# First attention of an audio tower on one core: twelve blocks of scores shifted on VectorE, transposes grouped by blocks, minima by pieces of 16 columns

## The chip, the cores and the metric

The kernel runs on one core of a Trainium2 chip. The metric is the time of one launch on the device in microseconds. Before the change the median of three runs is 1062.6 us (1061.24 to 1066.25).

## The reference, cut to what matters

The whole is a small audio tower: a patch embedding, an attention with a distance effect, a slice attention, a windowed attention and a mixture of eight experts. It has 16 sequences of 255 tokens (padded to 256), width 64. The change touches the first attention alone. With 8 heads of 8 columns, for each sequence and head, the reference does this:

```python
scores = jnp.einsum('bhqd,bhkd->bhqk', q, k) / jnp.sqrt(jnp.float32(dk))
mask = jnp.tril(jnp.ones((s, s), bool))
p_ = jax.nn.softmax(jnp.where(mask, scores, -1e+32), axis=-1) * mask
distcum = jnp.cumsum(p_, axis=-1)
disttotal = p_.sum(-1, keepdims=True)
pos = jnp.abs(idx[:, None] - idx[None, :]).astype(jnp.float32)
dist = jnp.sqrt(jnp.clip((disttotal - distcum) * pos, 0.0))
total_effect = jnp.clip(jnp.exp(dist * gamma), 1e-05, 100000.0)
scores = jnp.where(mask, scores * total_effect, -1e+32)
p = jax.nn.softmax(scores, axis=-1)
out = jnp.einsum('bhqk,bhkd->bhqd', p, v)
```

So there are two softmaxes with a running sum between them. The kernel keeps negated scores, so that the largest score is a minimum: the first minima (`top1`) belong to the first softmax, the second minima (`top2`) to the second.

## The kernel before, in words

The queries of one sequence are cut into 16 blocks of 16 queries. With 8 heads a block fills the 128 partitions, and block j needs only the keys up to its own, 16 (j + 1) columns. The 16 blocks lie packed in 2176 columns (`PACKED`), a long block beside a short one. TensorE makes the scores of a sequence in five groups of blocks (`BANKS`), which take turns in two banks of its memory; the groups have 512, 512, 512, 496 and 144 columns.

The stage runs over the 16 sequences b in a software pipeline (`pipeline`, with two turns ahead and two behind). Each engine has a function `step`, whose order is the order of its work. In turn b:

- VectorE does `scaled_scores(b-1)` (effects times scores into `Z`, L893, and the second minima, one reduction for each block, L898), `masked_scores(b+1)` (mask and first minima out of the banks, L867), `shifted_scores(b-1)` (subtract the second minimum for blocks 0 to 7, into `S2`, L906), `running_sums(b+1)` (the scan over 2176 columns, L876, and reciprocals), `heads_outputs(b-2)` (L913), `distances(b+1)` (L886) and `added(b-2)` (L917).
- ScalarE does `roots(b)` (16 logarithms, L791), `exponentials(b+1)` (16, L781), `inverse_sums(b-2)` (L804, L806), `shifted_exponentials(b-1)` (blocks 8 to 15 with the second minimum as bias, L812), `effects(b)` (L796 and two of L799) and `probabilities(b-1)` (three copies of transposed scores out of TensorE's memory into `PT`, L821, the first one with the exponential in it).
- TensorE does the weighted values of heads 0 to 3 of b-2 (L740), the scores of banks 2 to 4 of b+1 (L712), heads 4 to 7 of b-2, the first two thirds of the transposes of b-1 (L724), the projection of b-2 (L750), the last third of the transposes and the scores of banks 0 and 1 of b+2.

A wait stands in each function: bank n of the scores waits for the first minima of bank n-2, the first third of the transposes waits for the subtracted blocks (`s2_short`), the others for the exponentials of ScalarE (`s2_ready`). The third group of transposes uses the banks of the first, and so waits for the first copy. The first third holds the short blocks 0 to 7. The second and third hold the long blocks: their first 128 columns and their last 128. `S2` has one buffer; its parts are filled at the start, with zeros for the long blocks and with 1e30 for the short ones. The queries and values reach their tiles by transfers of SyncE (L682, L691).

## Time and profile before

| | us |
|---|---|
| median of three runs | 1062.6 |
| profiled execution | 1058.64 |
| its span | 1056.9 |
| TensorE busy in the span | 808.2 (76%) |
| VectorE busy | 800.3 (76%) |
| ScalarE busy | 581.8 (55%) |
| GpSimd busy | 111.9 (11%) |

The mean granted clock of TensorE over the span is 0.85 of full speed. Busy times are shares of the whole kernel, whose stages have different limits, so they do not tell what bounds the first attention. For that one reads the busy time in its stretch, then the timelines of the engines in one turn, and which idle time ends with which release. Idle time stands in square brackets ahead of an instruction, with the one that released it.

### The profile page before, as it was taken

The numbers are of one execution on the slowest core, as the hardware profiler recorded it, in microseconds if no ns is written. First come the engines' busy times: TensorE is split into PE (matmuls) and PEld (weight loads), VectorE is DVE, ScalarE is ACT, GpSimd is POOL, SyncE is SP. The second block draws the span as 40 slices with busy tenths as digits, with TensorE's granted clock in tenths as the row PEclk, the third lists the DMA queues.
The fourth block names the chain that finished last, engine by engine and source line by source line (L and its number), as shares of the span: only waits on it lengthen the run. The fifth ranks groups of instructions, "written<-read, shape, count | busy, mean of one in ns | idle before, by whom it ended". The sixth has DMA issues, their size and how long they took to land. (4 is left out here: it accounts for less than half of the span.)

```text
span 1056.9 us, 19294 instructions
## 1 busy us (share of the span) xinstructions
PE 808.2 (76%) x5734; PEld 655.3 (62%) x5734; DVE 800.3 (76%) x2772; ACT 581.8 (55%) x1288; POOL 111.9 (11%) x95
## 2 busy tenths in 40 slices
PE   8889527677776777667459998898678878689897
PEld 5766426667666676656327777777356656367675
DVE  5877678887888878851558888886388887577874
ACT  2555478899999898983013343333143433066653
POOL 2111000000000000000001111111054433000000
PEclk8999867788887788868569999999698987588988
DMA  4322000000010000000000000000000000000001
GB/s 141 110 86 95 6 7 6 7 5 5 5 8 7 5 5 5 5 3 1 1 0 2 1 0 0 0 0 2 0 2 0 0 1 1 1 1 0 0 1 41
DMA packets 54331, 14.89 MB, mean 14 GB/s; under 512 B 51088, under 2 KB 53264, under 8 KB 53392
## 3 DMA queue, kind: packets, MB, share of 16 engines
q1 hardware_dynamic: 54288, 14.37, 5.5%
q8 instruction: 21, 0.34, 0.1%
q14 instruction: 22, 0.18, 0.1%
HBM read 6.89 MB, written 1.05 MB: 8 GB/s over the span
## 5 line engine op out<-in xcount | busy, mean ns | idle before, releaser
L724 PE MATMUL psum<-W,S 128*128 128x128 f32 x384 | 72.2, 350 | 85.4 <-ACT S L812 44.8
L712 PE MATMUL psum<-QK,Qd 128*128 (+12 forms) x512 | 100.5, 354 | 30.2 <-DVE top L867 28.3
L712 PEld LDWEIGHTS psum<-QK,Qd 128*128 128x128 f32 x512 | 94.4, 231 | 39.0 <-DVE top L867 29.7
L724 PEld LDWEIGHTS psum<-W,S 128*128 128x128 f32 x384 | 59.1, 181 | 93.8 <-ACT S L812 48.8
L867 DVE CUSTOM_DVE_ANT_0 S<-psum,causal 128x256 f32<-128x256 f32 (+15 forms) x256 | 61.3, 296 | 47.3 <-PE psum L712 41.8
L740 PE MATMUL psum<-PT,Vm 128*128 128x128 f32 (+1 forms) x512 | 94.5, 341 | 3.5 <-issue 3.5
L1193 POOL TENSOR_TENSOR Wn<-Wn,winv 128x1024 f32<-128x1024 f32 x16 | 32.0, 2002 | 584.9 <-DVE winv L1231 584.9
L219 PE MATMUL psum<-fill_x,fill_w 128*128 128x512 bf16 x216 | 77.9, 430 | 10.7 <-PEq L178 6.6
L781 ACT ACTIVATE Ex<-S,top 128x256 f32<-128x256 f32 (+15 forms) x256 | 79.3, 396 | 10.2 <-DVE top L867 10.2
L740 PEld LDWEIGHTS psum<-PT,Vm 128*128 128x128 f32 x512 | 78.5, 199 | 10.2 <-issue 4.4
L791 ACT ACTIVATE Ex<-Ex,scale 128x256 f32<-128x256 f32 (+15 forms) x256 | 78.1, 396 | 11.3 <-DVE Ex L886 11.3
L876 DVE TENSOR_TENSOR_SCAN Ex<-tables_sb,Ex 128x2176 f32<-128x2176 f32 x16 | 75.1, 4692 | 9.2 <-ACT Ex L781 8.9
L821 ACT ACTIVATE PT<-psum 128x1024 f32<-128x1024 f32 x48 | 47.5, 1023 | 19.7 <-PE psum L724 19.3
L1366 PE MATMUL psum<-Kd,Qw 128*128 128x512 f32 x64 | 43.3, 812 | 18.0 <-DVE Qw L1491 11.8
L898 DVE TENSOR_REDUCE top<-Z 128x1 f32<-128x256 f32 (+15 forms) x256 | 52.8, 279 | 0.0
L812 ACT ACTIVATE S<-Z,top 128x144 f32<-128x144 f32 (+7 forms) x128 | 46.6, 445 | 0.0
L219 PEld LDWEIGHTS psum<-fill_x,fill_w 128*128 128x128 bf16 x216 | 25.3, 120 | 26.6 <-issue 20.4
L1630 PE MATMUL psum<-moe_xT,W 128*128 128x256 f32 x128 | 40.8, 477 | 0.0
L1465 POOL TENSOR_TENSOR Kd<-Kw,W 128x1024 f32<-128x1024 f32 x16 | 30.5, 1909 | 92.6 <-ACT Kw L1436 92.6
L1454 ACT ACTIVATE Aw<-Aw 128x1024 f32<-128x1024 f32 x16 | 16.9, 1057 | 42.2 <-POOL Aw L1470 42.2
L893 DVE SCALAR_TENSOR_TENSOR Z<-Ex,S 128x1088 f32<-128x1088 f32 x32 | 39.7, 1279 | 0.1
L886 DVE SCALAR_TENSOR_TENSOR Ex<-Ex,tables_sb 128x2176 f32<-128x2176 f32 x16 | 38.6, 2410 | 0.0
(296 smaller groups left out, 1845.7 us busy)
## 6 DMA issues: line engine op xcount, KB each, us to landing
tables_sb<-tables SPq DMA_DIRECT2D x1, 2176.0 KB, 8.5
chunks<-x_chunks SPq DMA_DIRECT2D x16, 128.5 KB, 2.1
Qd<-S SPq DMA_DIRECT2D x2, 1024.0 KB, 4.8
Vm<-S SPq DMA_DIRECT2D x2, 1024.0 KB, 4.5
Qd<-QK SPq DMA_DIRECT2D x128, 8.0 KB
W<-weights SPq DMA_DIRECT2D x1, 1842.0 KB, 12.8
Vm<-V SPq DMA_DIRECT2D x32, 32.0 KB, 2.3
out<-h_all SPq DMA_DIRECT2D x1, 1024.0 KB, 3.9
```

The source lines that it names most:

```text
L219: nc.tensor.matmul(psum[:, bank, :], fill_w[:], fill_x[:], start=True, stop=True)
L712: last = t_.matmul(psum[:, (u * NB + n) % 2, at:at + SPAN[j]], Qd[:, u, j].rearrange("p h q -> p (h q)"), QK[:, bass.ds(b * ROWS, SPAN[j]) ...
L724: last = t_.transpose(psum[:, 2 + 2 * ((3 * u + c) % 2) + n // 4, (n % 4) * P:(n % 4 + 1) * P], S2[:, at:at + P], ident)
L740: last = t_.matmul(psum[:, 6 + u, kb * P:ROWS], vm[kb], mine, start=(h == 0 and kb == 0), stop=(h == H - 1 and kb == 0), skip_group_check= ...
L781: last = a.activation(Ex[:, u, OFF[j]:OFF[j] + SPAN[j]], S[:, u, OFF[j]:OFF[j] + SPAN[j]], ACT.Exp, bias=top1[:, u, k:k + 1], scale=-1.0)
L791: last = a.activation(at, at, ACT.Ln, scale=scale[:, u, k:k + 1])
L812: last = a.activation(S2[:, WIDE_OFF[j]:WIDE_OFF[j] + SPAN[j]], Z[:, OFF[j]:OFF[j] + SPAN[j]], ACT.Exp, bias=top2[:, u, j:j + 1], scale=-1.0)
L821: a.activation(PT[:, u, c * HALF * P:(c + 1) * HALF * P].rearrange("p (n q) -> p n q", q=P), psum[:, bank:bank + 2, :].rearrange("p k (n q ...
L867: last = v.tensor_tensor_reduce(S[:, u, OFF[j]:OFF[j] + SPAN[j]], psum[:, (u * NB + n) % 2, at:at + SPAN[j]], causal[:, 2 * P - SPAN[j]:], ...
L876: st.link(v.tensor_tensor_scan(Ex[:, u, 0:PACKED][:, ::-1], no_reset[:, ::-1], Ex[:, u, 0:PACKED][:, ::-1], 0.0, ALU.mult, ALU.add))
L898: last = v.tensor_reduce(top2[:, u, j:j + 1], Z[:, OFF[j]:OFF[j] + SPAN[j]], X, ALU.min)
L1366: last = t_.matmul(psum[:, SCORE_BANK + t, :], Qw[:, u, t].rearrange("p n q -> p (n q)"), Kd[:, u, t].rearrange("p h k -> p (h k)"), start ...
```

## The change

`LONG` is 12. VectorE now subtracts the second minima in blocks 0 to 11; ScalarE keeps blocks 12 to 15. The added blocks are followed by an own signal, `s2_mid`. The part of `S2` for blocks 8 to 11 is filled with 1e30 once, on GpSimd at the end of the stage before. The second group of transposes holds both halves of blocks 8 to 11 and waits for `s2_mid`, the third group both halves of blocks 12 to 15. The copies of the first two groups take the exponential in them. The second minima come from two reductions over pieces of 16 columns (`least`) and one scan from the right, which restarts at each block (`restart`); `top2` has one buffer. ScalarE does the first copy ahead of `effects`, the other two behind. On TensorE the heads and scores alternate in another order.

```diff
@@ one_columns (GpSimd), end of the stage before
             pool.wait_ge(zeroed, 80)
+            g.memset(S2[:, WIDE_OFF[HALF]:WIDE_OFF[LONG]], -NEG)
@@ VectorE, end of the stage before
+                    v.tensor_scalar(restart[:], tables[:, 1, QB - 1::QB], -1.0, -1e38, ALU.add, ALU.mult)
@@ transposes (TensorE)
-                            part = s2_ready if c else s2_short
+                            part = (s2_short, s2_mid, s2_ready)[c]
...
-                                at = P * n if c == 0 else WIDE_OFF[HALF + n] + P * (c - 1)
+                                at = P * n if c == 0 else WIDE_OFF[HALF + (c - 1) * 4 + n % 4] + P * (n // 4)
@@ step (TensorE)
                         if there(-2):
-                            weighted_values(b - 2, u, range(0, H // 2))
-                        if there(1):
-                            scores(b + 1, 1 - u, range(2, NB))
+                            weighted_values(b - 2, u, range(0, 2))
+                        if there(1):
+                            scores(b + 1, 1 - u, range(2, 4))
                         if there(-2):
-                            weighted_values(b - 2, u, range(H // 2, H))
+                            weighted_values(b - 2, u, range(2, 4))
+                        if there(1):
+                            scores(b + 1, 1 - u, range(4, NB))
+                        if there(-2):
+                            weighted_values(b - 2, u, range(4, H))
@@ shifted_exponentials (ScalarE)
-                        for j in range(HALF, NQ):
+                        for j in range(LONG, NQ):
@@ probabilities (ScalarE)
-                        for c in range(3):
+                        for c in thirds:
...
-                            a.activation(
-                                PT[:, u, c * HALF * P:(c + 1) * HALF * P].rearrange("p (n q) -> p n q", q=P),
-                                psum[:, bank:bank + 2, :].rearrange("p k (n q) -> p (k n) q", q=P),
-                                ACT.Copy if c else ACT.Exp, scale=1.0 if c else -1.0).then_inc(p_ready.sem, 1)
+                            thirds_of = PT[:, u].rearrange("p (k n) -> p k n", k=3 * HALF // 4)
+                            mine = thirds_of[:, 0:2] if c == 0 else thirds_of[:, 1 + c:4 + c:2]
+                            a.activation(mine, psum[:, bank:bank + 2, :], ACT.Copy if c == 2 else ACT.Exp,
+                                         scale=1.0 if c == 2 else -1.0).then_inc(p_ready.sem, 1)
@@ step (ScalarE)
                             shifted_exponentials(b - 1, 1 - u)
+                            probabilities(b - 1, 1 - u, (0,))
                         if there(0):
                             effects(b, u)
                         if there(-1):
-                            probabilities(b - 1, 1 - u)
+                            probabilities(b - 1, 1 - u, (1, 2))
@@ scaled_scores (VectorE)
+                        dve.wait_ge(s2_mid.sem, s2_mid.done(b, before=1))
...
-                        for j in SB_ORDER:
-                            for n, part in enumerate(PARTS):
-                                if OFF[j] == part.start:
-                                    st.wait(n + 1)
-                            last = v.tensor_reduce(top2[:, u, j:j + 1], Z[:, OFF[j]:OFF[j] + SPAN[j]], X, ALU.min)
-                        last.then_inc(y_used.sem, 1)
+                        for n, part in enumerate(PARTS):
+                            st.wait(n + 1)
+                            st.step(v.tensor_reduce(least[:, part.start // QB:part.stop // QB],
+                                                    Z[:, part].rearrange("p (c k) -> p c k", k=QB), X, ALU.min))
+                        st.wait()
+                        v.tensor_tensor_scan(top2[:, ::-1], restart[:, ::-1], least[:, ::-1], 0.0,
+                                             ALU.add, ALU.min).then_inc(y_used.sem, 1)
@@ shifted_scores (VectorE)
                         for j in range(HALF):
...
-                        last.then_inc(s2_short.sem, 1)
+                            shift(j).then_inc(s2_short.sem, 1) if j == HALF - 1 else shift(j)
+                        dve.wait_ge(t_ready.sem, t_ready.done(b, 1, before=1))
+                        for j in range(HALF, LONG):
+                            last = shift(j)
+                        last.then_inc(s2_mid.sem, 1)
```

## Rows read from the trace of the kernel before

**Rows 1.** Busy time and granted clock of the first attention, core 0, from stretches.

```profile
core 0: us, PE busy (x) PEld busy (x) DVE busy (x) ACT busy (x) POOL busy (x), PEclk, DMA share, GB/s
...
108.80:501.30 392.50, 271.09 (x1472) 243.43 (x1472) 303.26 (x1041) 324.73 (x770) 0.95 (x3) 0.78 0.06 5
```

**Rows 2.** Timeline of VectorE in one turn, with two distant scans.

```profile
start us, us, engine line op out<-in xcount [idle before <-releaser]
...
178.16 4.69 DVE L876 TENSOR_TENSOR_SCAN Ex<-tables_sb,Ex 128x2176 f32<-128x2176 f32 x1
...
267.11 4.69 DVE L876 TENSOR_TENSOR_SCAN Ex<-tables_sb,Ex 128x2176 f32<-128x2176 f32 x1
...
277.56 3.30 DVE L898 TENSOR_REDUCE top<-Z 128x1 f32<-128x256 f32 x16
281.21 0.42 DVE L867 CUSTOM_DVE_ANT_0 S<-psum,causal 128x256 f32<-128x256 f32 x1 [0.36 <-PE psum L712]
...
284.93 0.36 DVE L867 CUSTOM_DVE_ANT_0 S<-psum,causal 128x192 f32<-128x192 f32 x1 [2.09 <-PE psum L712]
...
287.30 1.43 DVE L906 TENSOR_SCALAR S<-Z,top 128x16 f32<-128x16 f32 x8
289.25 4.69 DVE L876 TENSOR_TENSOR_SCAN Ex<-tables_sb,Ex 128x2176 f32<-128x2176 f32 x1 [0.53 <-ACT Ex L781]
...
444.62 4.69 DVE L876 TENSOR_TENSOR_SCAN Ex<-tables_sb,Ex 128x2176 f32<-128x2176 f32 x1
```

**Rows 3.** Timeline of ScalarE in the same turn (columns as above).

```profile
269.88 1.61 ACT L812 ACTIVATE S<-Z,top 128x208 f32<-128x208 f32 x4
...
278.65 1.02 ACT L821 ACTIVATE PT<-psum 128x1024 f32<-128x1024 f32 x1 [1.14 <-PE psum L724]
279.57 4.88 ACT L791 ACTIVATE Ex<-Ex,scale 128x256 f32<-128x256 f32 x16
...
290.17 2.91 ACT L812 ACTIVATE S<-Z,top 128x144 f32<-128x144 f32 x8
```

**Rows 4.** Waits over twelve turns: who waited for whom, total us, times, longest.

```profile
DVE S L867 <- PE psum L712: 30.4, 17, 2.7
```

**Rows 5.** Stretches of two turns: busy time, then clock (columns as rows 1).

```profile
290.40:293.10 2.70, 0.00 (x0) 0.00 (x0) 2.70 (x1) 2.70 (x9) 0.00 (x0) 1.00 0.38 26
293.60:303.50 9.90, 7.66 (x29) 6.71 (x28) 9.46 (x26) 8.70 (x14) 0.00 (x0) 0.50 0.05 6
```

**Rows 6.** Timeline of TensorE in the same turn and the next.

```profile
281.04 2.83 PE L740 MATMUL psum<-PT,Vm 128*128 128x256 f32 x16
283.70 1.94 PE L712 MATMUL psum<-QK,Qd 128*128 x14
285.84 0.85 PE L712 MATMUL psum<-QK,Qd 128*128 x6 [0.20 <-DVE top L867]
286.53 2.87 PE L740 MATMUL psum<-PT,Vm 128*128 128x128 f32 x16
...
300.00 3.92 PE L712 MATMUL psum<-QK,Qd 128*128 x12
```

**Rows 7.** Groups of VectorE instructions by shape: busy us, mean ns, idle before.

```profile
L1220 DVE TENSOR_REDUCE wtop<-psum 128x16 f32<-128x1024 f32 x16 | 19.5, 1218 | 10.0 <-PE psum L1050 10.0
...
L1734 DVE TENSOR_TENSOR_SCAN count<-starts,eq 128x16 f32<-128x16 f32 x32 | 6.1, 192 | 4.8 <-DVE eq L1732 1.7
...
L906 DVE TENSOR_SCALAR S<-Z,top 128x128 f32<-128x128 f32 x16 | 4.5, 279 | 0.0
```

**Rows 8.** Timeline of GpSimd ahead of the stage.

```profile
108.58 0.15 POOL L847 MEMSET out_wb<- 128x64 f32 x1 [16.77 <-POOLq L452]
```

**Rows 9.** Timeline of ScalarE and TensorE in the last turns.

```profile
484.22 0.38 ACT L804 ACTIVATE inv<-psum 64x256 f32<-64x256 f32 x1 [7.91 <-PE psum L740]
...
493.08 5.48 PE L740 MATMUL psum<-PT,Vm 128*128 128x256 f32 x32 [1.16 <-issue]
```

More of the change, by code:

```diff
@@ L53 @@
 HALF = NQ // 2
+LONG = HALF + HALF // 2
 WIDE_OFF = [P * j if j < HALF else P * HALF + 2 * P * (j - HALF) for j in range(NQ)]
@@ L240, in build @@
         S2 = sb(attn_ctx, "S2", [P, WIDE])
+        restart = sb(attn_ctx, "restart", [P, PACKED // QB])
         tables_landed = sem("tables_landed")
@@ L654, in build @@
             Y = Ex[:, :, 1:]
-            top1, top2 = sb(ctx, "top1", [P, 2, NQ]), sb(ctx, "top2", [P, 2, NQ])
+            top1 = sb(ctx, "top1", [P, 2, NQ])
+            least, top2 = sb(ctx, "least", [P, PACKED // QB]), sb(ctx, "top2", [P, PACKED // QB])
             scale = sb(ctx, "scale", [P, 2, NQ])
@@ L668, in build @@
             e_ready, log_ready, root_ready, te_ready, y_used = Signal("e_ready"), Signal("log_ready"), Signal("root_ready"), Signal("te_ready", 2), Signal("effects_used")
-            s2_ready, s2_short, t_ready, p_ready = Signal("s2_ready"), Signal("s2_short"), Signal("t_ready", 3), Signal("p_ready", 3)
+            s2_ready, s2_mid, s2_short, t_ready, p_ready = Signal("s2_ready"), Signal("s2_mid"), Signal("s2_short"), Signal("t_ready", 3), Signal("p_ready", 3)
             pv_ready, inv_ready, o_ready, y_done, h_added = Signal("pv_ready"), Signal("inv_ready"), Signal("o_ready"), Signal("proj_ready"), Signal("attn_h_added")
@@ L677, in _ @@
                     open_signals(sp, [y_ready1, s_ready, top_ready, e_ready, log_ready, root_ready,
-                              te_ready, y_used, s2_ready, s2_short, t_ready, p_ready, pv_ready, inv_ready, o_ready, y_done, h_added])
+                              te_ready, y_used, s2_ready, s2_mid, s2_short, t_ready, p_ready, pv_ready, inv_ready, o_ready, y_done, h_added])
                     def queries(b, u):
@@ L810, in shifted_exponentials, with probabilities @@
                         act.wait_ge(t_ready.sem, t_ready.done(b, before=1))
[L811 removed]
+                        for j in range(LONG, NQ):
+                            at = OFF[j] // QB
                             last = a.activation(S2[:, WIDE_OFF[j]:WIDE_OFF[j] + SPAN[j]], Z[:, OFF[j]:OFF[j] + SPAN[j]],
[L813 removed]
+                                                ACT.Exp, bias=top2[:, at:at + 1], scale=-1.0)
                         last.then_inc(s2_ready.sem, 1)
[L816 removed]
+                    def probabilities(b, u, thirds):
                         act.wait_ge(pv_ready.sem, pv_ready.done(b, before=2))
[L818 removed]
+                        for c in thirds:
                             act.wait_ge(t_ready.sem, t_ready.done(b, c))
                             bank = 2 + 2 * ((3 * u + c) % 2)
[L821 to L824 removed]
+                            thirds_of = PT[:, u].rearrange("p (k n) -> p k n", k=3 * HALF // 4)
+                            mine = thirds_of[:, 0:2] if c == 0 else thirds_of[:, 1 + c:4 + c:2]
+                            a.activation(mine, psum[:, bank:bank + 2, :], ACT.Copy if c == 2 else ACT.Exp,
+                                         scale=1.0 if c == 2 else -1.0).then_inc(p_ready.sem, 1)
                     def step(b, u, there):
@@ L888, in scaled_scores @@
                     def scaled_scores(b, u):
-                        st = Steps(dve, shift_steps, 2, b)
+                        st = Steps(dve, shift_steps, 4, b)
+                        dve.wait_ge(s2_mid.sem, s2_mid.done(b, before=1))
                         dve.wait_ge(s2_ready.sem, s2_ready.done(b, before=1))
@@ L904, in shifted_scores, with shift @@
                         dve.wait_ge(t_ready.sem, t_ready.done(b, 0, before=1))
+                        def shift(j):
+                            at = OFF[j] // QB
+                            return v.tensor_scalar(S2[:, WIDE_OFF[j]:WIDE_OFF[j] + SPAN[j]], Z[:, OFF[j]:OFF[j] + SPAN[j]],
+                                                   top2[:, at:at + 1], None, ALU.subtract)
                         for j in range(HALF):
-                            last = v.tensor_scalar(S2[:, WIDE_OFF[j]:WIDE_OFF[j] + SPAN[j]], Z[:, OFF[j]:OFF[j] + SPAN[j]],
-                                                   top2[:, u, j:j + 1], None, ALU.subtract)
-                        last.then_inc(s2_short.sem, 1)
+                            shift(j).then_inc(s2_short.sem, 1) if j == HALF - 1 else shift(j)
[3 more added lines that the diff above has]
+                        last.then_inc(s2_mid.sem, 1)
                     def heads_outputs(b, u):
```

2 lines of the change are left out of this document (removed).

## The prediction

> **What bounds the kernel now.** I read the busy time by stage first. The first attention, 108.8 to 501.3 us, is 392.5 of the 1056.9 us of the span, and ScalarE is busy for 324.7 us of it, VectorE for 303.3, TensorE for 271.1 at a mean granted clock of 0.78 [rows 1]. No other stage is touched. Then I read the timelines of the three engines over one turn of the loop. Twelve turns lie between the scans at 178.16 and 444.62 us, so a turn takes 266.46 / 12 = 22.20 us [rows 2].
>
> ScalarE is busy for 324.7 / 16 = 20.3 us of that [rows 1]. Its one long idle time in a turn is 1.14 us, the wait of the third copy of transposed scores for TensorE [rows 3]. On VectorE the turn from the scan at 267.11 to that at 289.25 is 22.14 us, with 2.98 us idle: 0.36 ahead of the first masked score (it is there in every turn and also where no one else is late, so I count it as work), 2.09 for the scores of the third bank, 0.53 for ScalarE's exponentials [rows 2]. Summed over the twelve turns VectorE waits 30.4 us for the scores, 2.5 us a turn [rows 4]. So ScalarE is the fullest engine, VectorE has 22.14 - 2.62 = 19.52 us of work, and the two are tied together by TensorE, which comes late with scores.
>
> At the high clock TensorE has 5.3 us of weighted values a turn (twice four heads) and 4.6 of scores [rows 6], beside transposes: far less than a turn. But it loses its clock. It idles 2.7 us at clock 1.00, and then 9.9 us follow at 0.50, though it is busy for 7.66 us of them [rows 5]. What that costs: two banks of scores took 3.92 us at the low level and took 1.94 at the high one [rows 6].
>
> **The change part by part.**
>
> *Four blocks leave ScalarE.* Eight shifted exponentials take 2.91 us. The four that go have 144 to 192 columns; those of 208 to 256 columns took 1.61 us as a run of four, so the four that go are worth 2.91 - 1.61 = 1.30 us [rows 3].
>
> *They come to VectorE.* Eight subtractions of 16 to 128 columns fill 1.43 us, 0.18 each [rows 2], and one of 128 columns alone takes 279 ns [rows 7], of which a part lies under the one before. Four more of 144 to 192 columns lie between 4 x 0.18 = 0.72 and 4 x 0.30 = 1.20 us; I take 0.86 and add 0.08 for the new wait between the eighth and the ninth: 0.94 us.
>
> Here a rule speaks against the change. The Trainium skill, page "Perfetto Trace Analysis", section "Optimizing Scalar/DVE Operations", says that work which both engines can do is faster on VectorE where a performance mode exists, but that giving some to ScalarE may be right once VectorE is saturated. The rows agree with the first half: 0.28 us for 128 columns on VectorE [rows 7] against 1.61 / 4 = 0.40 us for a block on ScalarE [rows 3]. For the second half, the sum below makes VectorE the bound, and with the four blocks left where they are its turn would be 0.94 us shorter.
>
> *Second minima.* Sixteen reductions take 3.30 us [rows 2]. They become two over 68 pieces of 16 columns, and a reversed scan over 136 columns. A reduction of 1024 columns into 16 takes 1.218 us here [rows 7]; with 64 columns more in proportion 1.29 us. The scans of 16 columns (192 ns) and 2176 columns (4692 ns) give 2.083 ns a column, so 136 take 0.44 us [rows 2, 7]. The sum is 2 x 1.29 - 0.08 + 0.03 + 0.44 = 2.97 us (0.08 lies under the one before, 0.03 is a wait for the engine's own last result, both estimates): 0.33 us saved. Its bounds: no saving, if pieces cost something of their own, and 0.5.
>
> *First copy ahead of the passes, transposes by blocks.* The middle third of the transposes now waits for VectorE alone. The first copy runs ahead of the two passes of effects, so the third group, which takes over its banks, is done under them. That removes ScalarE's wait of 1.14 us for it [rows 3]. ScalarE's work falls to 20.3 - 1.3 = 19.0 us a turn. It has room from here on; it is no longer the bound.
>
> *Order on TensorE.* Two heads, banks 2 and 3, two heads, bank 4, four heads, in place of four heads, banks 2 to 4, four heads. What is queued behind the wait for the first maxima is now bank 2, bank 3, the two heads and bank 4, and VectorE waits for each bank. Sixteen instructions of four heads fill 283.70 - 281.04 = 2.66 us, two heads 1.33; banks 2 and 3 take 1.94, bank 4 0.69, and its scores are seen 0.3 us later [rows 6]. From the first maxima to bank 4 that is 0.06 + 1.94 + 1.33 + 0.69 + 0.3 = 4.32 us. In the same stretch VectorE has the masked scores of banks 1, 2 and 3. All sixteen blocks fill 287.30 - 281.21 - 2.09 = 4.00 us [rows 2]; ten of them by count are 2.50 us, by columns (1520 of 2176) 2.79, and I take 2.65. So 1.7 us of waiting remains in a turn whatever ScalarE does. In the present kernel the two heads now ahead of bank 4 ran ahead of bank 2, and there they would now be covered. From bank 4 on, ScalarE's copies are ready after four heads, sums, four exponentials, a copy, the passes and two copies: 2.7 + 0.7 + 1.5 + 0.9 + 4.2 + 1.8 = 11.8 us. VectorE reaches the next first maxima after 0.5 + 2.4 + 5.5 + 2.5 + 2.4 + 3.0 + 0.4 + 0.8 = 17.5 us (last block masked, subtractions, sums, distances, scaling, minima, the fixed gap, first bank).
>
> *One-off parts.* The added fill of 1024 columns on GpSimd runs in 16.77 us in which that engine idles ahead of the stage [rows 8]. That costs nothing; without the cover it would be at most as long as the idle time, and by the columns some 1 us. The row of restarts is one short VectorE instruction ahead of the stage, 0.2 us. The new signal and waits issue no transfers; the queries' and values' transfers wait for later events and land several us early.
>
> *The sum of a turn.* VectorE: 19.52 - 0.33 + 0.94 + 1.7 = 21.83 us at the high clock, against 22.20. That is 0.37 less, over the 14 turns between first and last scan 5 us.
>
> *The drain.* After the last scan the turns follow ScalarE and TensorE one after the other. In the last, 493.08 - 484.22 = 8.86 us pass from the end of the sums to the next weighted values [rows 9]; 1.30 of the exponentials and at least one copy with its wait for transposes go, 2.4 us by the same steps. Three turns drain so: 7 us. With the clock high everywhere: -5 - 7 = -12 us.
>
> *The clock.* TensorE now has two pauses a turn: from the second group of transposes to the projection, which follows the scan (some 4.4 us), and from the first two heads to the first maxima: 17.5 - 11.8 - 1.3 = 4.4 us at the high clock, and some 1.3 if projection, transposes and two banks before it ran slow. The rows show a fall after 2.7 us of idleness [rows 5]. In a turn where the level is low when bank 2 starts, each of banks 2 and 3 takes 1.9 us instead of 0.97, and all of it goes to VectorE's wait: +1.9 us; with the two heads slow as well +3.2. The lower bound is nothing. The present kernel is at 0.50 in the transposes and in half of the turns still in the scores. I take half the turns at +1.9: 7 x 1.9 = +13 us.
>
> Total: -12 + 13 = +1 us on the profiled execution, 1058.64 us (span 1056.9 and 1.7 around it), so 1059.6. The median of the runs is 3.96 us above that execution, which gives 1063.6, rounded to 1063.
>
> **The rivals.** The sum is -12 + 1.9 times the number of disturbed turns. What this kernel's measurement can tell from no change is about 0.5%, 5.3 us, so up to 3 disturbed turns give faster and from 10 on slower.
>
> *A, the forecast*: 4 to 9 disturbed turns, 1058 to 1068. For it: the low level comes and goes today without one turn being like the next [rows 5]. Chance 0.38.
>
> *B, the clock holds*: TensorE's work is cut into more, shorter pieces, and the pause ahead of bank 2 does not bring it down. 0 to 3 disturbed turns, 1050.6 to 1056. Against it: a pause of 2.7 us does so today. Chance 0.25.
>
> *C, slower*: the pause ahead of bank 2 meets the low level in 10 or more turns; it decides from the tenth. With all 14, 1050.6 + 27 = 1077. For it: the pause comes in every turn and always just ahead of the scores on which VectorE waits. Chance 0.28, most of it below 1074.
>
> *D, scores never late*: if VectorE did not wait for bank 4 at all, another 1.7 x 14 = 24 us would go, about 1027; with half of it 1039. Against it stands the order itself: the two heads are queued between maxima and bank 4. Chance 0.06.
>
> *E, the change does not do what it says*: ScalarE still waits for the third group, as the projection stands ahead of it on TensorE and follows VectorE's scan. It costs up to 1.1 us a turn only if ScalarE is the bound, and it has 2.8 us of room: within A. Chance 0.03.
>
> **How the numbers follow.** Faster by over 0.5%: B and D and a little, 0.32. Within: A, E, 0.40. Slower: C, 0.28. The range leaves out D and the upper part of C: 1048 to 1074.
>
> **What would show it.** After: ScalarE with 2 us or more of idleness a turn, most of it behind maxima and weighted sums; the wait of 1.14 us gone; VectorE's wait in the masked scores moved from bank 2 to bank 4, 1.1 us or more there; two reductions of 1.28 us and a scan of 0.44; twelve subtractions in 2.4 us; turns of two lengths, 21.8 us and 23.7 or more, by the clock at bank 2. The prediction is wrong in its base if the turns at high clock are below 21.5 us, or if ScalarE's copies are not done when VectorE comes to the maxima; then two heads first would help.

## The result, and the profile after

| | before | after |
|---|---|---|
| median of 6 runs each, us | 1061.92 (1058.49 to 1066.25) | 1046.97 (1046.23 to 1051.17) |
| profiled execution, us | 1058.64 | 1046.23 |
| its span, us | 1056.9 | 1044.1 |
| first scan, last scan, first work of the next stage, us | 118.11, 444.62, 501.30 | 118.70, 440.02, 489.24 |
| granted clock, mean of the span | 0.85 | 0.87 |

The ratio is 0.9868, with a 95% interval from 0.9844 to 0.9891: faster by 15 us, a change under 2% but clear of the noise. Forecast was 1063, and the range began at 1048, so the result lies 1 us below it. The profiled executions differ by 12.4 us.

By stretches of the two spans: up to the first scan +0.6 us; the 15 turns from the first scan to the last 326.51 -> 321.32, -5.2; the drain 56.68 -> 49.22, -7.5; everything behind it 555.6 -> 554.9, -0.7. The sum is -12.8, so the change works inside the stage it touches. The busy time of the stage (columns as rows 1) shows the work moved from ScalarE to VectorE and a higher clock; [rows 1] has the same stage of before:

```profile
core 0: us, PE busy (x) PEld busy (x) DVE busy (x) ACT busy (x) POOL busy (x), PEclk, DMA share, GB/s
108.80:489.20 380.40, 257.64 (x1472) 235.21 (x1472) 310.06 (x899) 306.97 (x706) 1.17 (x4) 0.85 0.06 6
```

VectorE is now the fullest engine: 310.1 us of 380.4, before 303.3 of 392.5. ScalarE fell from 324.7 to 307.0 us.

One turn of VectorE's timeline, which answers to [rows 2]:

```profile
266.69 4.68 DVE L887 TENSOR_TENSOR_SCAN Ex<-tables_sb,Ex 128x2176 f32<-128x2176 f32 x1
...
277.13 2.46 DVE L908 TENSOR_REDUCE least<-Z 128x68 f32<-128x1088 f32 x2
279.63 0.44 DVE L911 TENSOR_TENSOR_SCAN top<-restart,least 128x136 f32<-128x136 f32 x1
280.43 0.42 DVE L878 CUSTOM_DVE_ANT_0 S<-psum,causal 128x256 f32<-128x256 f32 x1 [0.36 <-DVE top L911]
...
282.67 0.36 DVE L878 CUSTOM_DVE_ANT_0 S<-psum,causal 128x192 f32<-128x192 f32 x1 [0.62 <-PE psum L717]
...
285.50 0.23 DVE L878 CUSTOM_DVE_ANT_0 S<-psum,causal 128x64 f32<-128x64 f32 x1 [1.01 <-PE psum L717]
...
285.92 2.29 DVE L921 TENSOR_SCALAR S<-Z,top 128x16 f32<-128x16 f32 x12
288.13 4.68 DVE L887 TENSOR_TENSOR_SCAN Ex<-tables_sb,Ex 128x2176 f32<-128x2176 f32 x1
```

The turn takes 288.13 - 266.69 = 21.44 us. The two reductions and the scan take 280.07 - 277.13 = 2.94 us; the twelve subtractions fill 288.13 - 285.92 = 2.21 us. Two waits for scores are left, 0.62 us ahead of bank 2 and 1.01 ahead of bank 4, and the fixed gap of 0.36. Nothing is idle ahead of the subtractions or the scan: ScalarE isn't waited for any more.

ScalarE in the same turn, which answers to [rows 3]:

```profile
275.25 1.02 ACT L833 ACTIVATE PT<-psum 128x1024 f32<-128x1024 f32 x1 [0.21 <-PE psum L729]
...
288.05 0.38 ACT L813 ACTIVATE inv<-psum 64x256 f32<-64x256 f32 x1 [1.26 <-PE psum L745]
```

Its wait for the third group of transposes is 0.21 us where it was 1.14, and the long idle time is now behind the weighted sums (1.26 us).

The waits over the last twelve turns (waiting instruction, what it waited for, total us, times, longest), which answer to [rows 4]:

```profile
...
PE psum L755 <- DVE oT L934: 49.2, 12, 4.1
DVE S L878 <- PE psum L717: 22.6, 26, 2.0
...
ACT PT L833 <- PE psum L729: 1.9, 8, 0.3
```

VectorE waits 22.6 us for scores where it waited 30.4.

TensorE's timeline, which answers to [rows 6]: bank 2 of an early turn (172.41), then the turn shown above, bank 2 of the next one (302.90), and the one turn of the last twelve in which VectorE lost time by the clock (the high level is a granted clock of 1.00, 2.4 GHz, the low one 0.50, 1.2 GHz; a turn is called disturbed when its banks 2 and 3 meet the low level):

```profile
172.41 3.48 PE L717 MATMUL psum<-QK,Qd 128*128 x14 [5.09 <-DVE top L878]
...
272.42 1.09 PE L755 MATMUL psum<-out_wb,oT 128*128 128x64 f32 x4 [4.10 <-DVE oT L934]
273.30 1.92 PE L729 MATMUL psum<-W,S 128*128 128x128 f32 x8
275.01 3.50 PE L717 MATMUL psum<-QK,Qd 128*128 x12
278.34 1.51 PE L745 MATMUL psum<-PT,Vm 128*128 128x256 f32 x8
281.34 2.05 PE L717 MATMUL psum<-QK,Qd 128*128 x14 [1.48 <-DVE top L878]
...
284.56 0.75 PE L717 MATMUL psum<-QK,Qd 128*128 x6
...
302.90 2.04 PE L717 MATMUL psum<-QK,Qd 128*128 x14 [2.53 <-DVE top L878]
...
318.01 2.50 PE L717 MATMUL psum<-QK,Qd 128*128 x12
320.34 1.52 PE L745 MATMUL psum<-PT,Vm 128*128 128x256 f32 x8
324.34 2.69 PE L717 MATMUL psum<-QK,Qd 128*128 x14 [2.48 <-DVE top L878]
326.82 2.56 PE L745 MATMUL psum<-PT,Vm 128*128 128x128 f32 x8
```

And the clock in that last turn, in the projection and transposes, in the pause ahead of bank 2 and behind it (columns as rows 1), which answers to [rows 5]:

```profile
315.80:318.00 2.20, 2.20 (x12) 2.20 (x12) 2.20 (x3) 2.20 (x3) 0.00 (x0) 0.50 0.07 8
...
321.30:324.30 3.00, 0.56 (x4) 0.16 (x2) 2.61 (x10) 2.75 (x10) 0.00 (x0) 1.00 0.00 0
324.70:328.00 3.30, 3.30 (x18) 3.21 (x17) 1.99 (x17) 2.78 (x9) 0.00 (x0) 0.63 0.00 0
```

Read the rows from 272.42 to 275.01 with the other durations of the same operations: the projection takes 1.09 us where it takes 0.63 in other turns, eight transposes 1.92 (1.04 high), twelve instructions of scores 3.50 (2.14 high, see `e8_fills`). The granted clock of the row at 315.80 is 0.50. So the low level does follow the pause of 4.10 us ahead of the projection, and by the durations it does so in each of the twelve turns, for part or all of these three groups: the scores of banks 0 and 1 take 2.50 to 4.04 us in all of them. But VectorE is in its passes over distances, scaling and minima at that time, and waits for none of it. When bank 2 starts the level is high again: banks 2 and 3 take 2.04 or 2.05 us in ten turns and 2.10 in one. Only at 324.34 do they take 2.69, in a stretch whose mean clock is 0.63, with the two heads behind them at 2.56 instead of 1.50. VectorE's wait for bank 4 is 2.02 us there, and the turn is 23.09 us long where its neighbours are 21.44 and 21.56.

The lengths of the 15 turns, scan to scan, in us. Before: 17.33, 21.25, 21.47, then twelve of 22.14 to 22.39. After: 17.33, 22.14, 22.47, 21.49, 21.56, 21.44, 21.56, 21.44, 21.56, 23.09, 21.56, 21.44, 21.56, 21.44, 21.24. The third (22.47) is an early turn of the fill with the same loss: its banks 2 and 3 take 3.48 us, behind a pause of 5.09. So two of the 14 are disturbed. The second turn (22.14) met its banks 2 to 4 at the low level too, 5.01 us for 2.79, behind a pause of 15.57 us while the pipeline fills; the kernel before has this as well (4.44 us in its turn of 21.25), so it is counted apart.

The drain, which answers to [rows 9], first the sums on ScalarE:

```profile
475.27 0.38 ACT L813 ACTIVATE inv<-psum 64x256 f32<-64x256 f32 x1 [8.07 <-PE psum L745]
```

Then the next weighted values on TensorE:

```profile
481.03 5.48 PE L745 MATMUL psum<-PT,Vm 128*128 128x256 f32 x32 [1.16 <-issue]
```

From the sums to the next weighted values 481.03 - 475.27 = 5.76 us pass, 8.86 before.

### The profile page after: what moved, and what is told of

It reads as the page before. It is cut to its first block and busy times, and to the rows that moved or that the text cites. A ratio compares the mean times of both kernels' runs of the same rounds, so it can differ in the third digit from the quotient of the medians.

```text
span 1044.1 us, 19103 instructions
## 1 busy us (share of the span) xinstructions
PE 786.7 (75%) x5708; PEld 645.0 (62%) x5734; DVE 807.4 (77%) x2629; ACT 563.9 (54%) x1224; POOL 112.7 (11%) x96
## 5 line engine op out<-in xcount | busy, mean ns | idle before, releaser
L717 PE MATMUL psum<-QK,Qd 128*128 (+12 forms) x512 | 101.9, 358 | 54.3 <-DVE top L878 52.1
L745 PE MATMUL psum<-PT,Vm 128*128 128x128 f32 (+1 forms) x512 | 99.2, 347 | 8.9 <-issue 7.1
L790 ACT ACTIVATE Ex<-S,top 128x256 f32<-128x256 f32 (+15 forms) x256 | 81.9, 396 | 19.9 <-DVE top L878 19.8
L220 PE MATMUL psum<-fill_x,fill_w 128*128 128x512 bf16 x190 | 67.3, 423 | 9.8 <-PEq L179 7.4
L729 PE MATMUL psum<-W,S 128*128 128x128 f32 x384 | 58.8, 315 | 5.3 <-ACT PT L833 2.9
L729 PEld LDWEIGHTS psum<-W,S 128*128 128x128 f32 x384 | 53.7, 168 | 7.2 <-issue 3.1
L755 PE MATMUL psum<-out_wb,oT 128*128 128x64 f32 x64 | 14.0, 360 | 54.7 <-DVE oT L934 54.7
L755 PEld LDWEIGHTS psum<-out_wb,oT 128*128 128x128 f32 x64 | 12.0, 264 | 57.8 <-issue 57.8
L908 DVE TENSOR_REDUCE least<-Z 128x68 f32<-128x1088 f32 x32 | 39.4, 1271 | 0.0
```

Of the source, the lines that this page charges most:

```text
L220: nc.tensor.matmul(psum[:, bank, :], fill_w[:], fill_x[:], start=True, stop=True)
L717: last = t_.matmul(psum[:, (u * NB + n) % 2, at:at + SPAN[j]], Qd[:, u, j].rearrange("p h q -> p (h q)"), QK[:, bass.ds(b * ROWS, SPAN[j]) ...
L729: last = t_.transpose(psum[:, 2 + 2 * ((3 * u + c) % 2) + n // 4, (n % 4) * P:(n % 4 + 1) * P], S2[:, at:at + P], ident)
L745: last = t_.matmul(psum[:, 6 + u, kb * P:ROWS], vm[kb], mine, start=(h == 0 and kb == 0), stop=(h == H - 1 and kb == 0), skip_group_check= ...
L790: last = a.activation(Ex[:, u, OFF[j]:OFF[j] + SPAN[j]], S[:, u, OFF[j]:OFF[j] + SPAN[j]], ACT.Exp, bias=top1[:, u, k:k + 1], scale=-1.0)
```

## The experiments

Two theories went into the first four runs. Theory 1: the gain comes from ScalarE's copies being ready ahead of the first maxima, and the new order on TensorE, which suits late copies, costs its wait for bank 4 in each turn. Theory 2: the new order carries the gain, as it brings banks 2 and 3 earlier. Ratios are to the kernel before on the same chip, with their 95% intervals; other times are of the profiled executions, and the drain is the time from the last scan to the first work of the next stage.

**The old order on TensorE in the changed kernel.**

```diff
-                            weighted_values(b - 2, u, range(0, 2))
+                            weighted_values(b - 2, u, range(0, H // 2))
-                            scores(b + 1, 1 - u, range(2, 4))
+                            scores(b + 1, 1 - u, range(2, NB))
-                            weighted_values(b - 2, u, range(2, 4))
-                            scores(b + 1, 1 - u, range(4, NB))
-                            weighted_values(b - 2, u, range(4, H))
+                            weighted_values(b - 2, u, range(H // 2, H))
```

> The changed kernel with the former order on TensorE: heads 0 to 3, banks 2 to 4, heads 4 to 7. Theory 1 (the new order costs): after the change the copies are done some 5 us ahead of the first maxima, so four heads fit in front of bank 2, and without two heads in front of bank 4 VectorE's wait of 1.01 us there goes. The turn falls from 21.5 to about 20.7 us, the kernel from 1047 to about 1034. Theory 2 (the new order is part of the gain): bank 2 comes late again by 1.3 us or more, the turn is 22 us or more and the kernel 1055 to 1062.

Median 1030.7 us, ratio 0.9737 (0.9720 to 0.9754). Ten of the last twelve turns take 20.55 to 20.69 us, and their banks 2 and 3 at most 2.05 us. The first of the twelve takes 21.65, as its four heads ran slow (4.55 us for 2.83) and put bank 2 off. Drain 47.3 us. TensorE's timeline in one turn:

```profile
272.20 2.83 PE L745 MATMUL psum<-PT,Vm 128*128 128x256 f32 x16
276.13 2.05 PE L717 MATMUL psum<-QK,Qd 128*128 x14 [1.10 <-DVE top L874]
278.37 0.85 PE L717 MATMUL psum<-QK,Qd 128*128 x6 [0.19 <-DVE top L874]
```

VectorE's wait for scores over twelve turns:

```profile
DVE S L874 <- PE psum L717: 8.3, 12, 1.0
```

Four heads (2.83 us) now fit ahead of the maxima with 1.10 us to spare, and bank 4 follows bank 3 at once. VectorE waits 8.3 us over twelve turns, 0.7 a turn, all for bank 2; the 1.01 us ahead of bank 4 is gone. The new order costs 21.50 - 20.62 = 0.9 us a turn, and theory 1 holds. No kernel of the study is faster beyond its interval; two below (ratios 0.9734 and 0.9748) can't be told from it.

**The first copy ahead of the passes, alone, in the kernel before.**

```diff
                             shifted_exponentials(b - 1, 1 - u)
+                            probabilities(b - 1, 1 - u, (0,))
...
-                            probabilities(b - 1, 1 - u)
+                            probabilities(b - 1, 1 - u, (1, 2))
```

> The kernel before with one part of the change: the first copy ahead of the effects. Theory 1 (the copy is the part that gains): ScalarE loses its wait of 1.14 us, the third group of transposes and banks 0 and 1 are done under the effects, TensorE reaches bank 2 earlier; the turn falls to about 20.7 us, the kernel to about 1040. Theory 2 (the gain needs the relief of ScalarE): only part of the 1.14 us a turn comes back, since ScalarE keeps 20.3 us of work; the kernel is at 1050 or above.

Median 1038.7 us, ratio 0.9809 (0.9769 to 0.9848); turns of 20.62 to 20.81 us, drain 51.5. VectorE's wait for scores over twelve turns:

```profile
DVE S L868 <- PE psum L712: 7.9, 12, 0.7
```

Theory 1 holds again. This edit alone takes the turns as low as all parts together with the old order do: 308.3 us from first to last scan, against 309.3 in the run above. Between these two runs, the subtractions, minima and groups by blocks shorten a steady turn by less than 0.1 us (20.71 against 20.62); they show in the drain, 51.5 against 47.3.

**The new order alone, in the kernel before.** The edit of the first experiment the other way round.

> The kernel before with the new order on TensorE and nothing else. Theory 1: ScalarE is the bound here and the copies come just ahead of the first maxima; bank 2 comes 1.3 us earlier and bank 4 not earlier; 1062 with 5 us to either side. Theory 2 (the order gains by itself): 1050 or below.

Median 1057.3 us, ratio 0.9978 (0.9959 to 0.9996), turns of 21.5 to 22.3 us. Waits over twelve turns:

```profile
DVE S L871 <- PE psum L712: 27.5, 26, 1.5
ACT PT L825 <- PE psum L724: 13.7, 12, 1.1
```

The order by itself saves VectorE 2.9 of its 30.4 us, and ScalarE's wait for the third group stands. Theory 2 falls.

**The changed kernel with the first copy back behind the effects.**

```diff
                             shifted_exponentials(b - 1, 1 - u)
-                            probabilities(b - 1, 1 - u, (0,))
...
-                            probabilities(b - 1, 1 - u, (1, 2))
+                            probabilities(b - 1, 1 - u, (0, 1, 2))
```

> The changed kernel with the first copy behind the effects again. Theory 1 as the prediction had it (ScalarE has 2.8 us of room, VectorE and the scores bound the turn): the wait of 1.14 us returns inside the room, 1045 to 1051. Theory 2 (the first copy is what gains): 14 to 16 turns of 1.14 us return, 1062 or above.

Median 1046.1 us, ratio 0.9877 (0.9860 to 0.9893), the same as the changed kernel. Waits over twelve turns:

```profile
DVE S L877 <- PE psum L717: 19.9, 24, 1.0
...
ACT PT L833 <- PE psum L729: 13.7, 12, 1.1
```

ScalarE's wait is back in full, 13.7 us, 1.14 a turn, and the undisturbed turns stay at 21.44 and 21.56 us: ScalarE has the room. The whole is the same for two reasons that even out: from first to last scan it is 317.9 us, 3.4 less, with none of the last twelve turns disturbed, and the drain is 51.3, 2.1 more. So, for the turns, the early first copy isn't needed once the rest of the change relieves ScalarE. The same edit with TensorE's old order:

> The changed kernel with the former order on TensorE and the first copy behind the effects. Theory 1 (relief of ScalarE and early copy do the same thing, each brings the copies ahead of the maxima, and one is enough): the turn stays within 0.2 us of 20.62 and the ratio at 0.974 to 0.978. Theory 2 (with the order right the copy counts in full): 1.1 us a turn return, ratio 0.988 or above.

Median 1037.4 us, ratio 0.9734 (0.9701 to 0.9768), the wait of 13.7 us there as well. Seven of the last twelve turns take 20.56 to 20.69 us; the others reach up to 21.79, and the mean is 20.88, where the run with the early copy has 20.69. In these longer turns bank 2 starts late, behind scores of banks 0 and 1 at up to 4.08 us; part of this is the clock. Which part of the change stands in for the early copy here, the four blocks fewer on ScalarE or the transposes grouped by blocks, was not tried apart.

**Two heads first, then all of banks 2 to 4.** The prediction named this as the remedy should the copies be late.

```diff
-                            scores(b + 1, 1 - u, range(2, 4))
-                            weighted_values(b - 2, u, range(2, 4))
-                            scores(b + 1, 1 - u, range(4, NB))
-                            weighted_values(b - 2, u, range(4, H))
+                            scores(b + 1, 1 - u, range(2, NB))
+                            weighted_values(b - 2, u, range(2, H))
```

> The changed kernel with two heads, banks 2 to 4, then six heads on TensorE. It takes the two heads out from between bank 3 and bank 4 and leaves everything else. Theory 1 (those two heads are what VectorE waits for): the wait of 1.01 us at bank 4 goes, the turn is 20.6 us, the kernel as with the former order, 28 us under the kernel before. Theory 2 (it matters that four heads are done in the pause ahead of bank 2): the six heads end later, ScalarE's sums wait longer, and the kernel lies between the changed one and the one with the former order, 18 to 24 us under before.

Median 1050.7 us, ratio 0.986 (0.9797 to 0.9924). The turns repeat 24.5, 22.35, 20.56 and 21.32 us. TensorE's timeline in a long turn:

```profile
283.71 2.93 PE L745 MATMUL psum<-PT,Vm 128*128 128x256 f32 x8 [2.81 <-ACT PT L829]
287.49 5.01 PE L717 MATMUL psum<-QK,Qd 128*128 x20 [0.86 <-DVE top L874]
```

ScalarE's sums behind it:

```profile
298.52 0.38 ACT L809 ACTIVATE inv<-psum 64x256 f32<-64x256 f32 x1 [4.11 <-PE psum L745]
```

One turn in four does what was hoped: 20.56 us, with 0.62 us of waiting ahead of bank 2 and none shown ahead of bank 4. But six heads behind the banks hold back the sums, on which ScalarE waits 4.11 us; its copies come late for the next turn; TensorE stops 2.81 us for them and meets banks 2 to 4 at the low level, 5.01 us. Both theories had sized that too small: even theory 2 expected 18 to 24 us under the kernel before, and the medians differ by 13.

**ScalarE keeps blocks 8 to 11**, the rest of the change as it is (the second copy then has no exponential in it, and GpSimd's fill is left out). This tests the step that four more blocks cost VectorE 0.94 us a turn, and with it the rule of the Trainium skill, "Perfetto Trace Analysis", section "Optimizing Scalar/DVE Operations".

```diff
-                        for j in range(LONG, NQ):
+                        for j in range(HALF, NQ):
...
+                            if j == LONG - 1:
+                                last.then_inc(s2_mid.sem, 1)
...
-                        for j in range(HALF, LONG):
-                            last = shift(j)
-                        last.then_inc(s2_mid.sem, 1)
```

> The changed kernel, but blocks 8 to 11 are shifted and exponentiated on ScalarE as before, with the transposes by blocks, the minima by pieces, the early copy and the new order kept. Theory 1 (VectorE is the bound, so its 0.86 us of subtractions count in full): the turn falls from 21.50 to about 20.7 us, the kernel some 26 us under before. Theory 2 (relieving ScalarE is what gains): ScalarE gets back 1.30 us a turn and the kernel is at before minus 5 or slower than before.

Median 1049.7 us, ratio 0.9884 (0.9833 to 0.9934). VectorE's timeline at the scaling (effects times scores):

```profile
273.51 2.49 DVE L906 SCALAR_TENSOR_TENSOR Z<-Ex,S 128x1088 f32<-128x1088 f32 x2 [0.54 <-ACT Ex L807]
```

TensorE's, an undisturbed bank 2 (280.13), then slow scores of banks 0 and 1 (293.88) and a disturbed bank 2:

```profile
280.13 2.05 PE L716 MATMUL psum<-QK,Qd 128*128 x14 [2.21 <-DVE top L879]
...
293.88 3.06 PE L716 MATMUL psum<-QK,Qd 128*128 x12
...
301.38 2.71 PE L716 MATMUL psum<-QK,Qd 128*128 x14 [2.25 <-DVE top L879]
```

Undisturbed turns take 21.2 us, 0.3 less than in the changed kernel and not 0.94: VectorE now waits 0.54 us for ScalarE's effects ahead of the scaling. And five of the last twelve turns are disturbed, 22.85 to 22.9 us, as the one at 301.38. The drain is 54.3 us against 49.2. Theory 1's 26 us under the kernel before is missed, and so is theory 2. The same with TensorE's old order:

> As the run before (blocks 8 to 11 stay on ScalarE), with the former order on TensorE too. Against the changed kernel with the former order, whose turn is 20.62 us: theory 1 (VectorE bounds): VectorE has 0.86 us less, but ScalarE then has 20.3 us of work, so the turn is 20.4 to 20.6 us and the kernel the same to 3 us faster. Theory 2 (ScalarE's relief pays once the order is right): the turn is 21 us or more and the kernel 6 us or more slower.

Median 1034.9 us, ratio 0.9748 (0.9697 to 0.9798); turns of 20.24 and 20.60 us, mean 20.42, where the first experiment had 20.62; drain 54.9 against 47.3. From first to last scan it is 303.3 us against 309.3. What the turns save, the drain takes back, and the whole is the same (0.9748 against 0.9737).

**Fills in the pause ahead of the projection.** A fill is a small matmul of 128 columns whose result nobody reads. From here on the theories are on the clock, as recorded with each run: theory 1 here is that little is left to gain, theory 2 that much is.

```diff
                             transposes(b - 1, 1 - u, (0, 1))
+                            short_fill(u, 40)
```

> The changed kernel with 40 small filling matmuls of 128 columns on TensorE, whose results nobody reads, in its pause of 4.1 us ahead of the projection. Theory 1 (the clock takes little now, one turn of 14 is disturbed): the granted clock in the stage goes up from 0.84, projection, transposes and banks 0 and 1 get faster, but the time falls by 1 to 4 us at most. Theory 2 (the low level in transposes and banks 0 and 1 still costs in each turn): 8 us or more are gained.

Median 1053.9 us, ratio 0.9916 (0.9889 to 0.9944). TensorE's timeline in a disturbed turn:

```profile
299.17 1.04 PE L729 MATMUL psum<-W,S 128*128 128x128 f32 x8
300.05 2.14 PE L717 MATMUL psum<-QK,Qd 128*128 x12
302.31 1.57 PE L745 MATMUL psum<-PT,Vm 128*128 128x256 f32 x8
307.75 3.14 PE L717 MATMUL psum<-QK,Qd 128*128 x14 [3.87 <-DVE top L883]
```

Both theories missed, as both expected a gain. In this turn the fills did keep the level up behind them: transposes take 1.04 us and scores 2.14. But the two heads are then done sooner, the pause ahead of bank 2 grows to 3.87 us, and the level falls there, where it costs: 3.14 us for banks 2 and 3. In the last twelve turns seven are disturbed, and they are just the seven with scores of banks 0 and 1 at 2.14 us and a pause of 3.75 to 3.88 us. The fills did not keep the level up in the other five, which had these scores slow (2.76 to 3.27 us), a pause of 2.24 to 2.54 us, and banks 2 and 3 at 2.04 or 2.05. The mean clock of the span is 0.889, higher than the changed kernel's 0.873, and the kernel is slower.

**Fills ahead of bank 2**, in the kernel where ScalarE keeps its blocks, as it had five disturbed turns to lose. Before the 24 fills TensorE also waits for `added` of the sequence before.

```diff
                             weighted_values(b - 2, u, range(0, 2))
+                            short_fill(b - 2, u, 24)
```

> The kernel in which ScalarE keeps blocks 8 to 11 (new order on TensorE), whose turns alternate between 21.2 and 22.9 us, with 24 small filling matmuls behind the first two heads, in the pause of 2.2 us ahead of bank 2; nobody reads their results. Theory 1 (that pause brings the clock down in half the turns, and the low level in banks 2 and 3 and two heads costs 1.7 us each time): the turns of 22.9 us go, some 8 us are gained, ratio near 0.981. Theory 2 (the fall comes from the pause ahead of the projection or from the sum of both): turns of two lengths remain, ratio 0.986 to 0.992.

Median 1047.1 us, ratio 0.9844 (0.9814 to 0.9875). TensorE's timeline, the fills and bank 2:

```profile
295.72 1.50 PE L753 MATMUL psum<-fill_x,fill_w 128*128 128x128 bf16 x24
298.14 2.04 PE L716 MATMUL psum<-QK,Qd 128*128 x14 [0.92 <-DVE top L885]
```

The pause ahead of bank 2 is 0.92 us or less, banks 2 and 3 take 2.00 to 2.05 in all twelve turns, and the turns are 21.2 us. From first to last scan 323.1 -> 313.2 us, 9.9 less than the same kernel without fills. The drain grows by 2.8 us and other stretches by 4.8, so the whole gains 2.4 us on the profiled executions, and the intervals of the two ratios overlap. The same fills in the changed kernel:

> The changed kernel with 24 small filling matmuls behind the first two heads, in its pause of 2.5 us ahead of bank 2. One turn of 14 was disturbed there. Theory 1: that turn goes, 1 to 3 us gained, ratio 0.984 to 0.987. Theory 2 (the fillings shift the pattern of the clock or delay bank 2): several turns of 23 us, ratio 0.990 or above.

Median 1052.1 us, ratio 0.9881 (0.9852 to 0.9911). No turn of the last twelve is disturbed, banks 2 and 3 at 2.10 us or less in all, and with one turn to gain the turns part stays, 321.32 -> 320.96 us; the drain is 55.1 instead of 49.2. TensorE's timeline in the last turn of the drain shows why:

```profile
482.29 2.90 PE L745 MATMUL psum<-PT,Vm 128*128 128x256 f32 x8 [1.16 <-issue]
484.98 2.77 PE L754 MATMUL psum<-fill_x,fill_w 128*128 128x128 bf16 x24
487.54 4.55 PE L745 MATMUL psum<-PT,Vm 128*128 128x128 f32 x24
```

There are no scores to wait for any more, and the fills stand between the second and the third head, on the way to ScalarE's sums. From the first head to the sums 492.13 - 482.29 = 9.84 us pass here, and 486.54 - 481.03 = 5.51 in the changed kernel without fills; the two turns before add 1.0 and 0.5 us. That is the 5.9 us. In the last turn it is more than the 2.77 us of the fills, as the heads ran slow: the first two took 2.90 us, where they take 1.51 at the high level. Fills left out of the drain were not tried.

**Sixteen reductions again in the changed kernel.**

```diff
-                        for n, part in enumerate(PARTS):
-                            st.wait(n + 1)
-                            st.step(v.tensor_reduce(least[:, part.start // QB:part.stop // QB],
-                                                    Z[:, part].rearrange("p (c k) -> p c k", k=QB), X, ALU.min))
-                        st.wait()
-                        v.tensor_tensor_scan(top2[:, ::-1], restart[:, ::-1], least[:, ::-1], 0.0,
-                                             ALU.add, ALU.min).then_inc(y_used.sem, 1)
+                        for j in SB_ORDER:
+                            ...
+                            last = v.tensor_reduce(top2[:, at:at + 1], Z[:, OFF[j]:OFF[j] + SPAN[j]], X, ALU.min)
+                        last.then_inc(y_used.sem, 1)
```

> The changed kernel with the sixteen reductions of the kernel before in place of two reductions and a scan. VectorE has 0.3 us more in each turn. Theory 1 (VectorE bounds the turn and the clock keeps its pattern): high turns of 21.8 us, 5 us in all, ratio 0.990. Theory 2 (a turn of another length meets the falls of the clock otherwise, which decides more than the 0.3 us): half the turns at 23.4 us or more, ratio 1.00 or above, or none of them and ratio 0.988.

Median 1057.8 us, ratio 0.9936 (0.9915 to 0.9958). The reductions on VectorE's timeline:

```profile
281.29 3.29 DVE L911 TENSOR_REDUCE top<-Z 128x1 f32<-128x256 f32 x16
```

Banks 2 and 3 on TensorE's, in a disturbed turn:

```profile
285.86 2.79 PE L717 MATMUL psum<-QK,Qd 128*128 x14 [2.78 <-DVE top L878]
```

Undisturbed turns are 21.80 and 21.91 us, 0.35 more, where 0.33 was predicted. But the median is some 7 us above the changed kernel by the ratios, more than 14 x 0.35 = 4.9: four of the last twelve turns have banks 2 and 3 at 2.48 to 2.79 us and take 23.4 to 23.6, and an early one takes 24.00.

## Why the prediction was wrong

**The step that failed** is the last term of the sum: "I take half the turns at +1.9: 7 x 1.9 = +13 us". Two of the 14 turns were disturbed, at 1.6 us (23.09 - 21.50) and 1.0 us (22.47 - 21.50), together about 2.6. That is rival B, 0 to 3 disturbed turns, which had a chance of 0.25. The price of a turn was near; the count was off (2 where 7 were taken). It was taken from scores of the kernel before that meet the low level, those of banks 0 and 1; its banks 2 and 3 take 1.94 or 1.95 us, the high level, in all of the last twelve turns.

Of the 16.6 us between 1063.6 and 1046.97 this step makes 10.4. Another 3.2 is the last addition: the median was taken as 3.96 us above the profiled execution, and after the change it is 0.7 above. The rest, 3 us, is in the turns and the drain. So rival B, too, lay too high with its 1050.6 for no disturbed turn.

Why so few: the prediction had both halves and joined them wrongly. It gave the pause ahead of bank 2 as 4.4 us with the clock high, "and some 1.3 if projection, transposes and two banks before it ran slow". In the trace after, the groups behind the projection run slow in twelve turns of twelve, behind a pause ahead of the projection (4.10 us) that comes in every turn. They take up the pause that follows: it is 0.94 to 2.54 us in all twelve. The low level is met where it costs nothing, and the slow groups leave less of the pause where it would cost. The fills ahead of the projection show this from the other side: with the groups at the high level the pause was 3.75 to 3.88 us, and in all seven such turns bank 2 was slow. The late first copy too: pauses of at most 1.47 us, and none of twelve disturbed. That the shorter pause is what kept the clock up fits these three kernels, but isn't shown as a rule: the kernel where ScalarE keeps its blocks goes against it (under Open).

**The turn at high clock.** This base was too high as well. Predicted 21.83 us, measured 21.50 (mean of 21.44 and 21.56). By terms: subtractions 2.21 - 1.43 = 0.78 instead of 0.94; remaining wait 0.62 + 1.01 = 1.63 instead of 1.7; minima 2.94 instead of 2.97. That accounts for 0.26 of the 0.33 us. No idle time shows for the new wait between the eighth and ninth subtraction. The remaining wait stands in two places, where the prediction had all of it ahead of bank 4 ("1.1 us or more there", measured 1.01). Over 14 turns it is 4.6 us that came on top of the miss of the count. The prediction's own signs said that a turn below 21.5 us would put its base in the wrong; it stands just on that line.

The turns part nevertheless came out at the -5 us of the clean sum, and by chance: 14 turns at 21.50 us would have brought -8.2 (the first three turns of before were only 21.25 and 21.47 behind the fill of 17.33, which the sum of 14 x 0.37 did not look at); the two disturbed turns gave back 2.6, the second turn at 22.14 another 0.6.

**The drain.** Predicted -7, measured -7.5; in its last turn 8.86 -> 5.76 us, 3.1 where 2.4 was worked out (both from the start of the sums, which the prediction calls their end). From sums to sums the three turns gave 1.2, 2.5 and 3.1 us, and 0.7 came ahead of them. The total was right, its even spread over three turns was not.

**Order on TensorE.** Predicted: a wait of 1.7 us remains whatever ScalarE does, and the old order "would now be covered". Both are right in kind: the wait with the new order is 1.63 us, and with the old order the part ahead of bank 4 goes, 0.7 us stay ahead of bank 2, and the turn is 0.9 us shorter. The chain of ScalarE was worked out as done 17.5 - 11.8 = 5.7 us ahead of the maxima. In the turn shown the third copy ends at 275.25 + 1.02 = 276.27, and bank 2 starts, released by the maxima, at 281.34: 5.1 us.

**"With the four blocks left where they are its turn would be 0.94 us shorter"**: wrong. It was 0.3 us shorter with the new order and 0.2 with the old. The rule of the Trainium skill, "Perfetto Trace Analysis", section "Optimizing Scalar/DVE Operations", is that some work may go to ScalarE once VectorE is saturated. For the turns the traces agree, with a third or less of the size that a sum over one engine gives, since ScalarE's effects then come 0.54 us late for VectorE. The whole kernel gains nothing (0.9884 against 0.9868, and 0.9748 against 0.9737 with the old order), as the drain, which runs through ScalarE, grows by 5 to 7.6 us. The prediction's support for the rule's first half is weak: it sets a subtraction of 128 columns on VectorE beside exponentials of 208 to 256 columns on ScalarE, and no row shows a performance mode.

**What carries the gain.** The first copy ahead of the passes gives 20 us alone, and all of the change but that copy and the order gives 27: either will do for most of it. The prediction saw the removal of the 1.14 us but gave ScalarE's relief to both edits at once. The new order takes 14 us back (0.9868 against 0.9737): 28 us would have been gained without it.

**Open.** Why the same pause brings the level down in one turn and not in another isn't settled: 2.48 us at 324.34 did, 2.53 and 2.54 us in the turns on either side did not, and with sixteen reductions 2.78 to 2.89 us did in four turns and 2.77 to 2.89 us did not in three. In the kernel where ScalarE keeps its blocks the pause is 2.20 to 2.25 us in eleven turns of twelve, and the five disturbed ones are those in which the scores of banks 0 and 1 had run slow. That is the reverse of the pattern with the fills, so neither the pause alone nor the level before it alone decides. Open is also why the stretches ahead of the first scan and behind the stage, which the fills ahead of bank 2 don't touch, were 4.8 us longer in that run.

## What to carry to other kernels

When an engine is relieved, look again at every order that was written for its being late: here TensorE's order was changed, in a way that suits late copies, in the same step that made the copies early, and it cost half of the gain. A clock loss that may or may not happen is a count times a price: take the count from both ends into the range, and ask which pause comes first in the turn, since work that runs slow where nobody waits for it shortens the next pause. Count the turns of the drain by themselves: they follow another engine than the steady turns.

## What the runs showed of the hardware

- A higher mean clock is no sign of a faster kernel: fills in a pause raised it from 0.873 to 0.889 and the kernel was 0.5% slower, by 0.9916 against 0.9868; seven turns of twelve then met the low level where VectorE waits, and one before.
- At the low level eight transposes took 1.91 us for 1.04, the projection 1.09 for 0.63, twelve instructions of scores up to 4.04 for 2.14. Banks 2 and 3 took 2.69 for 2.04 in a stretch with a mean of 0.63.
- Twelve subtractions of 16 to 192 columns fill 2.21 us, 0.18 each, though one alone shows 0.23 to 0.31. Eight of 16 to 128 columns fill 1.43, so the four of 144 to 192 cost 0.20 each, hardly more.
- Minima into many pieces cost less than many minima: two reductions of 1088 columns into 68 take 1.27 us each, sixteen over whole blocks 3.29 us together.
